# A second exponential for the masked weights of one head pair, in every other unit of a graph attention

## The chip, the cores and the metric

One core of a Trainium2 chip. The metric is the time of one execution on the device, in microseconds; each kernel is run several times and the median counts. All stages of the program, two network layers, lie in one launch.

## The reference, cut to what matters

The input is `x` (16 batches of 512 nodes with 128 features) and `adj` (16 x 512 x 512 integers, here 0 or 1). The first layer is an attention with relations, and its masked sums are what the change touches:

```python
scores = jnp.einsum('bhid,bhjd->bhij', q, k) / np.sqrt(dh)      # 8 heads of 16
attn = jax.nn.softmax(scores, axis=-1)
for r in range(Wv.shape[0]):                                      # 4 relations
    v_r = (src @ Wv[r] + bv[r]).reshape(Bb, Nn, h, dh).transpose(0, 2, 1, 3)
    mask = (adj_matrix == r)[:, None]
    out = out + jnp.einsum('bhij,bhjd->bhid', attn * mask, v_r)
x = _ln(src + attn_out, g1, beta1)                                # then a feed-forward block
```

The second layer is two graph attentions of one head with `jnp.where(adj > 0, e, NEG)`, NEG = -9e15, and a second feed-forward block.

## The kernel before, in words

The program has an attention stage (`attention`, some 750 us of the span), a general form of it that runs only when `adj` holds anything but 0 and 1, and `encoders`, the rest. The change is in `attention` alone. As `adj` has two values, the sum over relations is written as weights times `v` of relation 0, plus weights times mask times the difference of the two `v`.

A batch is worked in eight **units** (`UNITS`): unit `u` is four heads (`g = u // 4`) and one block of 128 key nodes (`jc = u % 4`) against all 512 query nodes. Each engine has its instructions in the order in which they stand in its own `step`, which runs over the units; the engines meet only at semaphores. `batches` calls `step` for the first batch, then twice in each turn of a hardware loop, then for the last three. Nothing else sets the order.

For one unit, in the names of the code and with the lines of the profile:

- PE, `scores` (L817): four matmuls, keys by queries, into `st_ps`, four PSUM banks of 512 columns, one for each head. Row maxima are subtracted in the same matmul, by extra rows of `q_stack` and `k_stack`. `scores` of the next unit reuses the four banks, so each pair of heads waits for `exp_done` of the unit before.
- ACT, `exp_pair` (L459): the exponential of two banks at a time into `probs`, 1,024 columns, twice a unit. `probs` and `masked` have two slots, by `u % 2`.
- DVE, `mask_unit` (L599): `masked` = `probs` times `maskT` for the first two heads.
- POOL, `mask_pair` (L345): the same for the last two heads. It waits for `mask_done`, that is for DVE's half of the same unit.
- PE, `gather` (L835), one unit later: four matmuls with `probs`, and after a few other instructions four with `masked`, all accumulating into `out_ps`.

The row maxima for later units take most of DVE's time: PE's `natural` (L804) makes plain scores in `nat_ps`, two banks, and DVE's `take_nat` (L568) reduces each; a bank is free for the next `natural` when its reduction is done (`nat_used`). When a head group has its maxima, DVE's `split_max` (L576 to L583) splits them into three bf16 parts, PE's `turn_max` (L769) transposes those, in units 3 and 7, and ACT (L431) and DVE (L589) copy the halves into `q_stack`.

Around the units run the preparations of the next batches. For the prediction these matter: ACT's `measure_adj` (L452) at the end of unit 1; PE's `turn_mask` (L761) in units 4 and 6 with ACT's copy of it (`take_mask`, L419); ACT's `make_neg` (L425), which turns the mask of the next batch into 0 or NEG in bf16, for the second layer, and SP stores it (`store_neg`); ACT's `take_rest` (L413) in unit 6 and then POOL's `split_rest` (L336), which makes the third bf16 part of the queries and keys of the batch after next.

Of the kernel before, what the change touches and what calls it, by code (L numbers as in the profile page):

```python
# [6 lines left out]
BF16 = mybir.dt.bfloat16  # L7
I32 = mybir.dt.int32
ALU = mybir.AluOpType
ACT = mybir.ActivationFunctionType  # L10
# [43 lines left out]
def attention(nc, B, x, adj, weights, attn_dram, neg_dram, part_dram, consts, ahead, flag, general):  # L54
# [24 lines left out]
    with phase(nc) as (ctx, sems):  # L79
# [21 lines left out]
        k_stack = [sb(f"k_stack{p}", [STACK, HEADS, N], BF16) for p in range(2)]  # L101
        v_stat = [sb(f"v_stat{p}", [P, CH, T, HEADS, 32], F32) for p in range(2)]
        maskT = [sb(f"maskT{p}", [P, R, CH, N], BF16) for p in range(2)]
        neg_out = sb("neg_out", [P, CH, N], BF16)
        row_max = sb("row_max", [P, HG, HPG, CH], F32)
        max_part = sb("max_part", [P, CH, HPG, MROWS], BF16)
        max_rest = sb("max_rest", [P, CH, HPG], F32)
# [48 lines left out]
        max_turned, max_ready, max2_ready = sem("max_turned"), sem("max_ready"), sem("max2_ready")  # L156
        st_done, exp_done, mask_done, gathered = sem("st_done"), sem("exp_done"), sem("mask_done"), sem("gathered")
        pool_mask_done = sem("pool_mask_done")
        out_ready, out_turned, den_ready, norm_ready = sem("out_ready"), sem("out_turned"), sem("den_ready"), sem("norm_ready")
        norm_turned, back_ready = sem("norm_turned"), sem("back_ready")  # L160
        wo_done, attn_ready, attn_stored = sem("wo_done"), sem("attn_ready"), sem("attn_stored")
# [4 lines left out]

        nats_of = [[2, 3], [4, 5], [6, 7], [0, 1], [2, 3], [4, 5], [6, 7], [0, 1]]
        NMASK = R * 2
        CASTS = R if general else CH

        block = ctx.enter_context(nc.Block())

        def nats_in(u, b, last):

            if u < CH - 1:
                return b, 0, 1, nats_of[u]
            return b + 1, 1, (1 if u == UNITS - 1 else 0), ([] if last else nats_of[u])

        def nat_count(n, g):

# [24 lines left out]
        def _(sp):  # L205
# [37 lines left out]
                    for t in range(2):  # L243
                        load_rows(nc.sync, p, slice(0, HEADS), t, stack_loaded)

            def store_neg(n):
                after(neg_ready, 2 * (n + 1))
                sp.dma_start(neg_dram[n], neg_out[:]).then_inc(neg_stored, 16)

            def store_attn(n):  # L250
                after(attn_ready, n + 1)
# [21 lines left out]
            def step(b, p, first=False, last=False, b2=True, b3=True):  # L273
                if not first:
                    store_attn(b - 1)
                if last:
                    load_late()
                elif not b2:
                    load_ahead()
                if b3:  # L280
                    load_x(b + 3)
                if b2:
                    load_adj(b + 2)
                    load_stacks(b + 2, p)
                if not last and not general:
                    store_neg(b + 1)

            load_x(1)
            load_stacks(0, 0)
            load_adj(1)  # L290
            load_x(2)
            if not general:
                store_neg(0)
            load_stacks(1, 1)
            batches(sp, step)
            store_attn(B - 1)
# [6 lines left out]
        def _(pool):  # L303
# [34 lines left out]
            def mask_pair(b, p, u, first):  # L338

                if not (first and u < 2):  # L340
                    pool.wait_ge(gathered, b * UNITS + u - 1)
                pool.wait_ge(exp_done, (b * UNITS + u + 1) * 2)
                pool.wait_ge(mask_done, b * UNITS + u + 1)
                pool.wait_ge(mask_ready, (b + 1) * NMASK)
                nc.gpsimd.tensor_tensor(  # L345
                    masked[:, u % 2, 2:4, :], probs[:, u % 2, 2:4, :],
                    maskT[p][:, 0, u % CH, :].rearrange("p (a n) -> p a n", a=1).broadcast_to([P, 2, N]),
                    ALU.mult).then_inc(pool_mask_done, 1)
# [29 lines left out]
            nc.gpsimd.tensor_tensor(ahead["beta1_b2"][:], ahead["cols"][:, 1:2], ahead["cols"][:, 4:5], ALU.add).then_inc(bias_ready, 1)  # L378
            pool.wait_ge(half_ready, 1)
            if not general:  # L380
                pool.wait_ge(mask_done, B * UNITS)
            pool.wait_ge(late_in, 16 * 4)
            pool.wait_ge(res_ready, 1)
            nc.gpsimd.tensor_tensor(late[:, 2], late[:, 2], ahead["bo_rows"][:].rearrange("p (a d) -> p a d", a=1).broadcast_to([P, CH, D]),
# [7 lines left out]
        def _(act):  # L392
# [28 lines left out]
            def make_neg(n, p, c):  # L421

                act.wait_ge(mask_ready, NMASK * n + c + 1)
                act.wait_ge(neg_stored, (n + 1) * 16)
                nc.scalar.activation(neg_out[:, 2 * c:2 * c + 2, :], maskT[p][:, 0, 2 * c:2 * c + 2, :], ACT.Copy,  # L425
                                     scale=-NEG, bias=NEG).then_inc(neg_ready, 1)

            def take_max(n, p, g):
# [26 lines left out]
            def exp_pair(b, u, pair, first=False):  # L455
                act.wait_ge(st_done, (b * UNITS + u) * 2 + pair + 1)
                if pair == 0 and not (first and u < 2):
                    act.wait_ge(gathered, (b * UNITS + u - 1) * R)
                nc.scalar.activation(probs[:, u % 2, 2 * pair:2 * pair + 2, :], st_ps[:, 2 * pair:2 * pair + 2, :],  # L459
                                     ACT.Exp, scale=SCALE).then_inc(exp_done, 1)  # L460

            take_x(0)
            take_qk(0, 0, misc[:])
            take_qk(0, 1, st_ps[:, 0, :])
# [23 lines left out]
            def step(b, p, first=False, last=False, b2=True, b3=True):  # L488
                for u in range(UNITS):
                    def exp_next(pair):  # L490
                        if u + 1 < UNITS:
                            exp_pair(b, u + 1, pair, first)
                        elif not last:
                            exp_pair(b + 1, 0, pair)

                    if u == 0 and not first:
                        take_out(b - 1, 1)
                    if u == 4:
# [43 lines left out]
        def _(dve):  # L542
# [125 lines left out]
            def step(b, p, first=False, last=False, b2=True, b3=True):  # L668
# [11 lines left out]

                for u in range(UNITS):
                    n, _, g, nats = nats_in(u, b, last)
                    early = nats and u % CH < CH - 1
                    half_of_maxima(u)
                    if general:
                        for k in nats:
                            take_nat(n, g, k)
                        maxima(u)
                        read_a(b, p, u, first, last)
                        read_b(b, p, u, first, last)  # L690
                        for r in range(R):
                            for pair in range(2):
                                mask_unit(b, p, u, pair, r, first)
                    else:
                        if early:
                            take_nat(n, g, nats[0])
                        if u > 0:
                            read_b(b, p, u - 1, first, last)
                        if last and u >= CH - 1:
                            mask_both(b, p, u)  # L700
                        else:
                            mask_unit(b, p, u, 0, 0, first)
                        if early:
# [36 lines left out]
        def _(pe):  # L740
# [63 lines left out]
                    nc.tensor.matmul(nat_ps[:, j, :], q_stack[p][0:KROWS, h, c * P:(c + 1) * P],  # L804
                                            k_stack[p][0:KROWS, h, :], start=True, stop=True).then_inc(nat_done, 1)

            def scores(b, p, u, first=False):

                g, jc = u // CH, u % CH
                for pair in range(2):  # L810
                    if jc == 0:
                        pe.wait_ge((max_ready, max2_ready)[pair], b * HG + g + 1)
                    if not (first and u == 0):
                        pe.wait_ge(exp_done, (b * UNITS + u - 1) * 2 + pair + 1)
                    for i in range(2):
                        h = g * HPG + 2 * pair + i
                        last = nc.tensor.matmul(st_ps[:, 2 * pair + i, :], k_stack[p][0:STACK, h, jc * P:(jc + 1) * P],  # L817
                                                q_stack[p][0:STACK, h, :], start=True, stop=True)
                    last.then_inc(st_done, 1)

            def gather(b, p, u, r, last=False):
# [6 lines left out]
                elif general:  # L828
                    pe.wait_ge(mask_done, ((b * UNITS + u) * R + r + 1) * 2)
                else:  # L830
                    pe.wait_ge(mask_done, b * UNITS + u + 1)
                    if not (last and u >= CH - 1):
                        pe.wait_ge(pool_mask_done, b * UNITS + u + 1)
                for i in range(HPG):
# [48 lines left out]
            def step(b, p, first=False, last=False, b2=True, b3=True):  # L883
                q = 1 - p
                for u in range(UNITS):
# [7 lines left out]
                    if have:  # L893
                        if pu % CH == 0:
                            pe.wait_ge(out_ready, pb * HG + pu // CH)
                        gather(pb, pp, pu, -1)
                    if u == 3:
                        turn_max(b, 1)
                    if u == 7 and not last:
# [11 lines left out]
                    if nats and not general and u % CH == 0:  # L911
                        natural(n, np_, g, nats[1])
                    if u + 1 < UNITS:
                        scores(b, p, u + 1)
                    elif not last:
                        scores(b + 1, q, 0)
                    if general:
# [1051 lines left out]
```

## Time and profile before

| | us |
|---|---|
| median of 3 runs | 1236.16 |
| lowest and highest run | 1231.58, 1237.74 |
| the execution profiled, its own time | 1237.07 |
| its span, first to last instruction | 1235.3 |
| PE busy in the span | 1104.0 (89%) |
| DVE busy | 973.3 (79%) |
| ACT busy | 750.6 (61%) |
| POOL busy | 631.8 (51%) |

The span lies 1.8 us under the execution's own time. Busy is the time in which an engine had an instruction under way; matmuls overlap, so a matmul's row is longer than what it adds to the stream, and distances from start to start tell that. PE's granted clock is 1.00 at 2.4 GHz and 0.50 at 1.2 GHz; its mean over the execution is 0.968. In a timeline row the bracket is the engine's idle time ahead of the row and the instruction that ended it.

### The profile page before, as it was taken

To read this page: it belongs to the slowest core of one execution; us is meant where nothing else is said; L and a number is where in the kernel's file an instruction comes from. 1 tells how busy PE (TensorE), PEld (TensorE's weight loads), DVE (VectorE), ACT (ScalarE), POOL (GpSimd) and SP (SyncE) were. 2 spreads that over 40 slices of the span, in tenths; PEclk is the share of its full clock that TensorE was granted. 3 is DMA by queue.
4 is the path that set the end of the run, shared out by engine and by line. 5 is a ranking of instruction groups with operands and counts; after the bars stand their busy time and mean duration, and the time that the engine had idled before them with its cause. 6 is when DMAs were issued, how large, how long until landed. Compare 5 with 4: busy or idle time off the path is not lost. (4 is left out here: it accounts for less than half of the span.)

```text
span 1235.3 us, 23225 instructions
## 1 busy us (share of the span) xinstructions
PE 1104.0 (89%) x7114; PEld 587.2 (48%) x7114; DVE 973.3 (79%) x2179; ACT 750.6 (61%) x1114; POOL 631.8 (51%) x458
## 2 busy tenths in 40 slices
PE   3889999899899899999999996999967999999985
PEld 1223233323323323323323322777756888888864
DVE  3888888888888888888888885555568899999952
ACT  3565676666666667667567563655646666666641
POOL 4466656655656666656565632556412444444442
PEclk7899999999999999999999997999988999999998
DMA  6635425534544552652652512223413233333220
GB/s 136 132 81 120 94 89 108 93 101 94 93 104 91 110 101 78 143 86 75 128 94 77 88 49 63 75 84 100 137 53 111 95 112 92 104 110 92 77 61 18
DMA packets 88377, 115.81 MB, mean 94 GB/s; under 512 B 9856, under 2 KB 61440, under 8 KB 88320
## 3 DMA queue, kind: packets, MB, share of 16 engines
q1 hardware_dynamic: 87280, 114.40, 38.0%
q10 hardware_dynamic: 1040, 0.72, 0.3%
q8 instruction: 27, 0.44, 0.2%
q14 instruction: 30, 0.25, 0.1%
HBM read 81.54 MB, written 33.55 MB: 93 GB/s over the span
## 5 line engine op out<-in xcount | busy, mean ns | idle before, releaser
L568 DVE TENSOR_REDUCE row_max_f<-nat_ps_f 128x1 f32<-128x512 f32 x512 | 326.9, 683 | 79.2 <-PE nat_ps_f L804 77.4
L345 POOL TENSOR_TENSOR masked_f<-probs_f,maskT_f 128x1024 f32<-128x1024 f32 x123 | 262.1, 2131 | 241.6 <-DVE masked_f L599 108.6
L459 ACT ACTIVATE probs_f<-st_ps_f 128x1024 f32<-128x1024 f32 x256 | 251.3, 1023 | 82.5 <-PE st_ps_f L817 81.4
L804 PE MATMUL nat_ps_f<-k_stack_f,q_stack_f 96*128 96x512 bf16 x512 | 168.3, 394 | 45.6 <-DVE row_max_f L568 24.3
L599 DVE TENSOR_TENSOR masked_f<-probs_f,maskT_f 128x1024 f32<-128x1024 f32 x123 | 170.6, 1387 | 0.5
L835 PE MATMUL out_ps_f<-masked_f,v_stat_f 128*32 128x512 f32 x1024 | 143.3, 610 | 0.5 <-DVE masked_f L610 0.5
L804 PEld LDWEIGHTS nat_ps_f<-k_stack_f,q_stack_f 96*128 96x128 bf16 x512 | 40.3, 98 | 217.6 <-DVE row_max_f L568 146.7
L835 PE MATMUL out_ps_f<-probs_f,v_stat_f 128*32 128x512 f32 x1024 | 138.6, 614 | 0.6 <-issue 0.2
L817 PE MATMUL st_ps_f<-q_stack_f,k_stack_f 108*128 108x512 bf16 x512 | 134.2, 381 | 0.3
L1594 ACT ACTIVATE g_E<-g_tm,g_neg_top 128x512 f32<-128x512 f32 x128 | 90.5, 710 | 17.3 <-DVE g_neg_top L1815 17.3
L326 POOL TENSOR_SCALAR adj_is_f<-adj_in_f 128x512 bf16<-128x512 int32 x64 | 95.3, 1490 | 3.3 <-DMA adj_in_f<-in_adj 3.3
L1810 DVE CUSTOM_DVE_ANT_0 g_tm<-g_tm,g_neg 128x512 f32<-128x512 f32 x128 | 95.7, 793 | 0.0
L1800 DVE SCALAR_TENSOR_TENSOR g_tm<-t_ff_ps,g_uv,g_a 128x512 f32<-128x512 f32 x128 | 87.0, 741 | 10.0 <-ACT g_a L1586 10.0
L817 PEld LDWEIGHTS st_ps_f<-q_stack_f,k_stack_f 108*128 108x128 bf16 x512 | 47.6, 98 | 61.0 <-issue 13.6
L1521 POOL TENSOR_TENSOR g_whs<-g_wh,g_inv_sums 128x520 f32<-128x520 f32 (+1 forms) x32 | 37.8, 1181 | 74.0 <-DVE g_inv_sums L1821 57.1
L1699 PE MATMUL t_ff_ps<-g_whs,g_E 128*128 128x130 f32 x512 | 65.0, 288 | 7.4 <-POOL g_whs L1521 7.4
L1285 PE MATMUL t_ff_ps<-t_yT,t_w 128*128 128x512 f32 x128 | 60.0, 613 | 10.4 <-SPq L1161 9.4
L1699 PEld LDWEIGHTS t_ff_ps<-g_whs,g_E 128*128 128x128 f32 x512 | 63.5, 204 | 7.8 <-POOL g_whs L1521 6.5
L1756 PE MATMUL t_y_ps<-g_w_ff,g_rT 128*128 128x128 f32 x512 | 65.7, 275 | 0.0
L1275 PE MATMUL t_y_ps<-t_w,t_gT 128*128 128x128 f32 x512 | 65.1, 275 | 0.0
L1714 PE MATMUL t_z_ps<-g_whs,g_E 128*128 128x128 f32 x512 | 65.0, 275 | 0.0
L1714 PEld LDWEIGHTS t_z_ps<-g_whs,g_E 128*128 128x128 f32 x512 | 62.3, 192 | 4.3 <-issue 4.3
(168 smaller groups left out, 1827.9 us busy)
## 6 DMA issues: line engine op xcount, KB each, us to landing
adj_in_f<-in_adj SPq DMA_DIRECT2D x16, 1024.0 KB, 5.2
g_neg<-neg SPq DMA_DIRECT2D x32, 512.0 KB, 3.4
part<-qk_part_f SPq DMA_DIRECT2D x16, 768.0 KB, 3.3
q_stack_f<-part SPq DMA_DIRECT2D x90, 128.0 KB, 4.3
k_stack_f<-part SPq DMA_DIRECT2D x90, 128.0 KB, 7.5
neg<-neg_out_f SPq DMA_DIRECT2D x16, 512.0 KB, 8.8
x_in_f<-in_x SPq DMA_DIRECT2D x16, 256.0 KB, 2.8
attn<-attn_sb_f SPq DMA_DIRECT2D x16, 256.0 KB, 2.0
```

Source lines behind the costliest of these rows:

```text
L326: nc.gpsimd.tensor_scalar(adj_is[:, rows], adj_in[:, rows], value, None, op).then_inc(adj_cast, 1)
L345: nc.gpsimd.tensor_tensor(masked[:, u % 2, 2:4, :], probs[:, u % 2, 2:4, :], maskT[p][:, 0, u % CH, :].rearrange("p (a n) -> p a n", a=1). ...
L459: nc.scalar.activation(probs[:, u % 2, 2 * pair:2 * pair + 2, :], st_ps[:, 2 * pair:2 * pair + 2, :], ACT.Exp, scale=SCALE).then_inc(exp_d ...
L568: nc.vector.tensor_reduce(row_max[:, g, k // 2, c:c + 1], nat_ps[:, j, :], AX_X, ALU.max).then_inc(nat_used, 1)
L599: nc.vector.tensor_tensor(masked[:, slot, 2 * pair:2 * pair + 2, :], probs[:, u % 2, 2 * pair:2 * pair + 2, :], maskT[p][:, r, u % CH, :]. ...
L804: nc.tensor.matmul(nat_ps[:, j, :], q_stack[p][0:KROWS, h, c * P:(c + 1) * P], k_stack[p][0:KROWS, h, :], start=True, stop=True).then_inc( ...
L817: last = nc.tensor.matmul(st_ps[:, 2 * pair + i, :], k_stack[p][0:STACK, h, jc * P:(jc + 1) * P], q_stack[p][0:STACK, h, :], start=True, s ...
L835: done = nc.tensor.matmul(out_ps[32 * i:32 * i + 32, :], v_stat[p][:, jc, t, g * HPG + i, :], src[:, i, :], start=(jc == 0 and t == 0), st ...
L1594: nc.scalar.activation(E[l][:, c, :], tm[l][:, p, c, :], ACT.Exp, bias=neg_top[l][:, p, c:c + 1], accum_out=sums[l][:, c:c + 1]).then_inc( ...
L1699: last = nc.tensor.matmul(w_parts[:, i // 2, i % 2, 0:D + 2], E[0][:, c, i * P:(i + 1) * P], whs[0][:, c, :], start=(c == 0), stop=(c == C ...
L1714: last = nc.tensor.matmul(o_ps[:, i, :], E[1][:, c, i * P:(i + 1) * P], whs[1][:, c, :], start=False, stop=(c == CH - 1))
L1810: nc.vector.tensor_tensor_reduce(out=tm[l][:, p, c, :], in0=tm[l][:, p, c, :], in1=neg[l][:, c, :], scale=1.0, scalar=LOWEST, op0=ALU.add, ...
```

## The change

In units 0, 2, 4 and 6 (`TWICE`; in the last batch 0 and 2) the first two heads' masked weights are no longer a product on DVE. After ACT has taken the plain exponential of these two banks, PE adds the negative mask to them, with two matmuls of the identity by `neg_out` that accumulate onto the scores (`mask_scores`), and ACT takes the exponential again, now straight into `masked` (`exp_masked`). A score with NEG added has the exponential 0. The next unit's scores of that pair wait for the second exponential (`act_mask_done`). POOL's half is as before, but in these units it no longer waits for DVE. `neg_out` has two buffers, since it is now read through the whole batch. The other units are as they were.

```diff
+        TWICE = () if general else (0, 2, 4, 6)
...
                 pool.wait_ge(exp_done, (b * UNITS + u + 1) * 2)
-                pool.wait_ge(mask_done, b * UNITS + u + 1)
+                if u not in TWICE:
+                    pool.wait_ge(mask_done, by_dve(b, u, False))
...
+            def exp_masked(b, u):
+
+                act.wait_ge(score_masked, by_act(b, u))
+                nc.scalar.activation(masked[:, u % 2, 0:2, :], st_ps[:, 0:2, :], ACT.Exp, scale=SCALE).then_inc(act_mask_done, 1)
...
+                    if u in TWICE and not (last and u >= CH - 1):
+                        exp_masked(b, u)
                     if u == 0 and not first:
                         take_out(b - 1, 1)
...
-                        else:
+                        elif u not in TWICE:
                             mask_unit(b, p, u, 0, 0, first)
...
+            def mask_scores(b, p, u):
+
+                pe.wait_ge(exp_done, (b * UNITS + u) * 2 + 1)
+                pe.wait_ge(neg_ready, 2 * b + 1 + (u % CH) // 2)
+                for i in range(2):
+                    last = nc.tensor.matmul(st_ps[:, i, :], ident_b[:], neg_out[p][:, u % CH, :], start=False, stop=True,
+                                            skip_group_check=True)
+                last.then_inc(score_masked, 1)
...
                     if not (first and u == 0):
                         pe.wait_ge(exp_done, (b * UNITS + u - 1) * 2 + pair + 1)
+                    if pair == 0 and before_in(b, u, last):
+                        pe.wait_ge(act_mask_done, by_act(*before_in(b, u, last)))
...
-                    pe.wait_ge(mask_done, b * UNITS + u + 1)
+                    if u in TWICE and not (last and u >= CH - 1):
+                        pe.wait_ge(act_mask_done, by_act(b, u))
+                    else:
+                        pe.wait_ge(mask_done, by_dve(b, u, last))
...
                         gather(pb, pp, pu, -1)
+                    if u in TWICE and not (last and u >= CH - 1):
+                        mask_scores(b, p, u)
                     if u == 3:
                         turn_max(b, 1)
```

How PE's order stands at the turn from unit 6 to the next batch, from the gather of unit 5 on. Before:

```order
L835 MATMUL out_ps_f<-probs_f,v_stat_f 32x512 x4
L804 MATMUL nat_ps_f<-k_stack_f,q_stack_f 128x512 x2
L835 MATMUL out_ps_f<-masked_f,v_stat_f 32x512 x4
L761 MATMUL misc_f<-ident_b,adj_is_f 128x128 x8
L817 MATMUL st_ps_f<-q_stack_f,k_stack_f 128x512 x4
L835 MATMUL out_ps_f<-probs_f,v_stat_f 32x512 x4
L769 MATMUL nat_ps_f<-ident_b,max_part_f 12x128 x8
L835 MATMUL out_ps_f<-masked_f,v_stat_f 32x512 x4
L804 MATMUL nat_ps_f<-k_stack_f,q_stack_f 128x512 x2
L817 MATMUL st_ps_f<-q_stack_f,k_stack_f 128x512 x4
L804 MATMUL nat_ps_f<-k_stack_f,q_stack_f 128x512 x2
```

And now, with the changed kernel's line numbers (L875 is the gather, L825 `natural`, L782 the mask's transposes, L854 the scores, L790 the maxima's):

```order
L875 MATMUL out_ps_f<-probs_f,v_stat_f 32x512 x4
L838 MATMUL st_ps_f<-neg_out_f,ident_b 128x512 x2
L825 MATMUL nat_ps_f<-k_stack_f,q_stack_f 128x512 x2
L875 MATMUL out_ps_f<-masked_f,v_stat_f 32x512 x4
L782 MATMUL misc_f<-ident_b,adj_is_f 128x128 x8
L854 MATMUL st_ps_f<-q_stack_f,k_stack_f 128x512 x4
L875 MATMUL out_ps_f<-probs_f,v_stat_f 32x512 x4
L790 MATMUL nat_ps_f<-ident_b,max_part_f 12x128 x8
L875 MATMUL out_ps_f<-masked_f,v_stat_f 32x512 x4
L825 MATMUL nat_ps_f<-k_stack_f,q_stack_f 128x512 x2
L854 MATMUL st_ps_f<-q_stack_f,k_stack_f 128x512 x4
L825 MATMUL nat_ps_f<-k_stack_f,q_stack_f 128x512 x2
```

The mask matmuls (L838) stand behind the gather of the unit before and ahead of everything else of unit 6; nothing else moved.

ACT's order at the same place, from the two exponentials of unit 6 on. Before:

```order
L459 ACTIVATE probs_f<-st_ps_f 128x1024 x2
L425 ACTIVATE neg_out_f<-maskT_f 128x1024
L419 ACTIVATE maskT_f<-misc_f 128x1024
L459 ACTIVATE probs_f<-st_ps_f 128x1024
L413 ACTIVATE qk_part_f<-qk_rest_f 128x1024
L431 ACTIVATE q_stack_f<-nat_ps_f 12x1024
L459 ACTIVATE probs_f<-st_ps_f 128x1024 x3
L425 ACTIVATE neg_out_f<-maskT_f 128x1024
```

And now (L473 is the plain exponential, L479 the second one, L433 the mask's copy, L427 and L445 stand for L413 and L431):

```order
L473 ACTIVATE probs_f<-st_ps_f 128x1024 x2
L439 ACTIVATE neg_out_f<-maskT_f 128x1024
L479 ACTIVATE masked_f<-st_ps_f 128x1024
L433 ACTIVATE maskT_f<-misc_f 128x1024
L473 ACTIVATE probs_f<-st_ps_f 128x1024
L427 ACTIVATE qk_part_f<-qk_rest_f 128x1024
L445 ACTIVATE q_stack_f<-nat_ps_f 12x1024
L473 ACTIVATE probs_f<-st_ps_f 128x1024 x3
L439 ACTIVATE neg_out_f<-maskT_f 128x1024
```

The second exponential of unit 6 came in between the making of the negative mask and the copy of the turned mask. In unit 2 it stands likewise behind the measuring of the adjacency (`adj_dist`):

```order
L466 ACTIVATE adj_dist_f,dist_sum_f<-adj_in_f 128x2048
L478 REGISTER_ALU
L479 ACTIVATE masked_f<-st_ps_f 128x1024
L454 ACTIVATE out_nT_f<-misc_f 128x512
L470 ISA
L473 ACTIVATE probs_f<-st_ps_f 128x1024
```

There it came in ahead of `take_back` (L440 before, L454 now) and of the exponentials of unit 3.

## Rows read from the trace of the kernel before

**Rows 1.** The page's busy times, share of the span and instructions of each engine.
```profile
PE 1104.0 (89%) x7114; PEld 587.2 (48%) x7114; DVE 973.3 (79%) x2179; ACT 750.6 (61%) x1114; POOL 631.8 (51%) x458
```

**Rows 2.** Busy time of each engine in one batch: stretch, length, busy, clock, DMA.
```profile
402.15:446.68 44.53, 41.19 (x260) 14.24 (x260) 38.30 (x59) 29.29 (x35) 27.13 (x14) 1.00 0.46 100
```

**Rows 3.** Waits from 100 to 800 us: engine, line, releaser, total us, times, longest.
```profile
PE nat_ps_f L804 <- DVE row_max_f L568: 20.2, 40, 1.1
...
PE nat_ps_f L769 <- DVE max_part_f L583: 14.2, 29, 0.8
...
PE nat_ps_f L804 <- ACT q_stack_f L431: 9.9, 28, 0.4
```

**Rows 4.** Durations of ACT's exponential (page) and DVE's mask (minimum, median, maximum).
```profile
L459 ACT ACTIVATE probs_f<-st_ps_f 128x1024 f32<-128x1024 f32 x256 | 251.3, 1023 | 82.5 <-PE st_ps_f L817 81.4
...
L599 DVE TENSOR_TENSOR masked_f<-probs_f,maskT_f x123: 1206/1215/2320, 50.0 to 729.0; 128x1024 f32<-128x1024 f32 x123
```

**Rows 5.** Timeline of PE in unit 0: start, duration, operation.
```profile
410.61 0.60 PE L804 MATMUL nat_ps_f<-k_stack_f,q_stack_f 96*128 96x512 bf16 x2
411.05 1.03 PE L817 MATMUL st_ps_f<-q_stack_f,k_stack_f 108*128 108x512 bf16 x4
...
412.65 0.39 PE L804 MATMUL nat_ps_f<-k_stack_f,q_stack_f 96*128 96x512 bf16 x1 [0.21 <-DVE row_max_f L568]
412.98 0.70 PE L753 MATMUL misc_f<-wv_f,xT_f 128*128 128x256 f32 x2
```

**Rows 6.** Timeline of DVE in unit 0.
```profile
411.31 1.28 DVE L568 TENSOR_REDUCE row_max_f<-nat_ps_f 128x1 f32<-128x512 f32 x2
```

**Rows 7.** Timeline of PE in units 2 and 3.
```profile
418.50 1.06 PE L835 MATMUL out_ps_f<-probs_f,v_stat_f 128*32 128x512 f32 x8
419.50 0.61 PE L804 MATMUL nat_ps_f<-k_stack_f,q_stack_f 96*128 96x512 bf16 x2
...
421.52 1.03 PE L817 MATMUL st_ps_f<-q_stack_f,k_stack_f 108*128 108x512 bf16 x4
422.39 0.68 PE L753 MATMUL misc_f<-wv_f,xT_f 128*128 128x256 f32 x2
423.00 1.06 PE L835 MATMUL out_ps_f<-probs_f,v_stat_f 128*32 128x512 f32 x8
424.36 0.44 PE L769 MATMUL nat_ps_f<-ident_b,max_part_f 128*12 128x128 bf16 x5 [0.29 <-DVE max_part_f L583]
```

**Rows 8.** Timeline of PE in units 6 and 7 and at the turn to the next batch.
```profile
443.55 0.62 PE L761 MATMUL misc_f<-ident_b,adj_is_f 128*128 128x128 bf16 x8
...
444.96 1.07 PE L835 MATMUL out_ps_f<-probs_f,v_stat_f 128*32 128x512 f32 x8
446.68 0.44 PE L769 MATMUL nat_ps_f<-ident_b,max_part_f 128*12 128x128 bf16 x5 [0.65 <-DVE max_part_f L583]
...
448.49 0.60 PE L804 MATMUL nat_ps_f<-k_stack_f,q_stack_f 96*128 96x512 bf16 x2 [0.34 <-ACT q_stack_f L431]
...
451.16 0.39 PE L804 MATMUL nat_ps_f<-k_stack_f,q_stack_f 96*128 96x512 bf16 x1 [1.10 <-DVE row_max_f L568]
```

**Rows 9.** Timeline of ACT: the end of unit 1, then units 6 and 7.
```profile
420.93 0.20 ACT L452 ACTIVATION_READ_ACCUMULATOR adj_dist_f<-adj_in_f 128x1 f32 x1
...
444.20 1.02 ACT L419 ACTIVATE maskT_f<-misc_f 128x1024 bf16<-128x1024 bf16 x1 [1.05 <-PE misc_f L761]
...
446.03 1.06 ACT L413 ACTIVATE qk_part_f<-qk_rest_f 128x1024 bf16<-128x1024 f32 x1
```

**Rows 10.** Timeline of POOL and of DVE in unit 7.
```profile
447.16 2.13 POOL L336 TENSOR_TENSOR qk_part_f<-qk_rest_f,qk_part_f 128x1024 bf16<-128x1024 f32 x1 [1.23 <-ACT qk_part_f L413]
...
448.06 2.32 DVE L599 TENSOR_TENSOR masked_f<-probs_f,maskT_f 128x1024 f32<-128x1024 f32 x1
```

**Rows 11.** Stretches of low granted clock, the first and last of four: columns as in rows 2.
```profile
135.70:139.10 3.40, 3.40 (x15) 0.53 (x18) 1.69 (x4) 0.64 (x1) 0.73 (x1) 0.50 0.40 111
...
541.90:545.30 3.40, 3.40 (x18) 0.33 (x10) 1.91 (x4) 0.00 (x0) 0.00 (x0) 0.50 0.60 108
```

More of the change, by code:

```diff
@@ L103, in attention @@
         maskT = [sb(f"maskT{p}", [P, R, CH, N], BF16) for p in range(2)]
-        neg_out = sb("neg_out", [P, CH, N], BF16)
+        neg_out = [sb(f"neg_out{p}", [P, CH, N], BF16) for p in range(2)]
         row_max = sb("row_max", [P, HG, HPG, CH], F32)
@@ L158, in attention @@
         pool_mask_done = sem("pool_mask_done")
+        score_masked, act_mask_done = sem("score_masked"), sem("act_mask_done")
         out_ready, out_turned, den_ready, norm_ready = sem("out_ready"), sem("out_turned"), sem("den_ready"), sem("norm_ready")
@@ L177, in nats_in, with by_dve, by_act @@
             return b + 1, 1, (1 if u == UNITS - 1 else 0), ([] if last else nats_of[u])
+        def by_dve(b, u, last):
+            if general:
+                return b * UNITS + u + 1
+            whole = UNITS - len(TWICE)
+            return b * whole + sum(1 for w in range(u + 1) if w not in TWICE or (last and w >= CH - 1))
+        def by_act(b, u):
+            return b * len(TWICE) + sum(1 for w in range(u + 1) if w in TWICE)
         def nat_count(n, g):
@@ L244, in load_stacks, with store_neg @@
                         load_rows(nc.sync, p, slice(0, HEADS), t, stack_loaded)
-            def store_neg(n):
+            def store_neg(n, p):
                 after(neg_ready, 2 * (n + 1))
-                sp.dma_start(neg_dram[n], neg_out[:]).then_inc(neg_stored, 16)
+                sp.dma_start(neg_dram[n], neg_out[p][:]).then_inc(neg_stored, 16)
             def store_attn(n):
@@ L285, in step @@
                 if not last and not general:
-                    store_neg(b + 1)
+                    store_neg(b + 1, 1 - p)
             load_x(1)
@@ L292, in _ @@
             if not general:
-                store_neg(0)
+                store_neg(0, 0)
             load_stacks(1, 1)
@@ L380, in _ @@
             if not general:
-                pool.wait_ge(mask_done, B * UNITS)
+                pool.wait_ge(mask_done, by_dve(B - 1, UNITS - 1, True))
             pool.wait_ge(late_in, 16 * 4)
@@ L424, in make_neg @@
                 act.wait_ge(neg_stored, (n + 1) * 16)
-                nc.scalar.activation(neg_out[:, 2 * c:2 * c + 2, :], maskT[p][:, 0, 2 * c:2 * c + 2, :], ACT.Copy,
+                nc.scalar.activation(neg_out[p][:, 2 * c:2 * c + 2, :], maskT[p][:, 0, 2 * c:2 * c + 2, :], ACT.Copy,
                                      scale=-NEG, bias=NEG).then_inc(neg_ready, 1)
@@ L805, in natural, with before_in, scores @@
                                             k_stack[p][0:KROWS, h, :], start=True, stop=True).then_inc(nat_done, 1)
-            def scores(b, p, u, first=False):
+            def before_in(b, u, last):
+                n, w = (b, u - 1) if u else (b - 1, UNITS - 1)
+                return (n, w) if w in TWICE and not (last and u and w >= CH - 1) and not (isinstance(n, int) and n < 0) else None
+            def mask_scores(b, p, u):
[5 more added lines that the diff above has]
+                last.then_inc(score_masked, 1)
+            def scores(b, p, u, first=False, last=False):
                 g, jc = u // CH, u % CH
@@ L913, in step @@
                     if u + 1 < UNITS:
-                        scores(b, p, u + 1)
+                        scores(b, p, u + 1, last=last)
                     elif not last:
```

## Prediction

> **What bounds the kernel now.** I read the busy times first [rows 1]: PE 89%, DVE 79%, ACT 61%, POOL 51%. The change touches only the attention, the first 750 us, so I cut out one batch of its steady loop, 402.15 to 446.68 [rows 2]: of 44.53 us PE is busy 41.19, DVE 38.30, ACT 29.29, POOL 27.13. PE is idle 3.3 us of it. The table of waits over the attention and its edges says on whom [rows 3]: 20.2 us on DVE's row maxima before L804, 14.2 on DVE's split of the maxima before L769, 9.9 on ACT's copy of the maxima. Over some 14 batches that is 2.4 us a batch on DVE and 0.7 on ACT. So PE sets the pace nearly everywhere, and DVE only at three places of a batch: unit 0, unit 3, and the turn from unit 7 to the next batch. What the change is worth is read at these places.
>
> **What is removed, added and moved.** In units 0, 2, 4 and 6:
>
> - DVE loses L599, 1.22 us on the median and up to 2.32 [rows 4], so 4.9 us a batch or more.
> - ACT gains a second exponential of the shape of L459, 1.02 us [rows 4], 4.1 us a batch. ACT has 15.2 us free [rows 2]; where it is late is looked at below.
> - PE gains two matmuls of 512 columns in bf16. The four score matmuls, of that size, start at 421.52 and their successor, L753, starts 0.87 later [rows 7], 0.22 each; so a pair costs 0.44, and four pairs **1.76 us a batch**. The lower bound is 0 (a pair that fits into a wait), the upper 0.60, a pair of L804 from its first start to its last end [rows 8].
> - POOL's share of a masked unit need not wait for DVE there and starts earlier. That frees nobody on PE: the gathers of masked weights show no idle on POOL.
> - The store of the negative mask alternates between two buffers; the DMAs stay the same in number, size and queue order, so I cost it at nothing. The double buffer is what lets PE read the mask while the next batch's is made.
>
> The Trainium skill (TensorE: Matmul & The Clock Gate, Back-to-back issue gap) gives about 131 ns per 512-column matmul in a stream of weight loads and matmuls. By it the four pairs would cost 1.05 us and not 1.76, and the total below would be some 9 us lower. The 0.87 us for four in this trace disagrees, and the trace decides.
>
> **A walk through one batch.** I carry PE's lateness S against the batch of before.
>
> Unit 0: the mask pair makes S 0.44. But here PE waited for DVE: after the scores at 411.05 it could have gone on at 411.92, yet the next pair of L804 had its second half start at 412.65 and L753 started at 412.98 [rows 5]. DVE's mask lay between the two pairs of maxima it waited for. Without that mask DVE waits for PE instead: L804 at 410.61 [rows 5] moves to 411.05, its first half ends 0.39 later, and DVE starts at 411.44 and not at 411.31 [rows 6]. So 0.31 of 0.44 is absorbed. S = 0.13.
>
> Unit 2: S = 0.57. The scores of unit 3 overwrite the banks that the second exponential reads, so they now wait for it. ACT gets to it only after measuring the adjacency, which ended at 421.13 [rows 9]; with S 0.13 that is 421.26, plus 1.02 gives 422.28 and the hand-over some 0.05. PE would be there at 421.52 + 0.57 = 422.09, and loses 0.24. S = 0.81.
>
> Unit 3: PE waited for the split of the maxima before L769 at 424.36; the gather before it began at 423.00, and such a gather takes 1.00 (418.50 to 419.50, all in [rows 7]), so the slack was 0.36. DVE, without its mask, and no longer held up by POOL's, which also starts earlier, is done well before. S = 0.45. The wait on ACT's copy, 0.40, only shifts.
>
> Units 4 and 6: 0.44 each and nothing to absorb it, since DVE's maxima there wait for PE's own matmuls, not for the mask. **S = 1.33** when PE turns the mask in unit 6.
>
> Unit 7: before, PE waited 0.65 for L769 at 446.68, then 0.34 for ACT at 448.49, then 1.10 for DVE at 451.16 [rows 8]. The first wait now goes: DVE's split, without its mask, is early. The second hangs on ACT, whose copy stands behind L413. And the last wait ends a chain: PE's mask transposes (443.55) release ACT's copy (444.20), then ACT runs an exponential and L413 (446.03), then POOL's L336 starts (447.16), and DVE's mask of unit 7, which began 0.90 later, took 2.32 and not 1.22 and ended only 1.09 after POOL [rows 8 to 10]: a tensor_tensor of DVE stands still while POOL runs one. All of that chain hangs on the transposes of unit 6, and so moves by the whole 1.33. DVE's own start moves less, as the 0.72 of slack before L769 is used up: L769 comes at 444.96 + 1.33 + 1.00 = 447.29, and 1.38 later, at 448.67, DVE reaches its mask. POOL starts at 447.16 + 1.33 = 448.49. POOL is still first, by 0.18, so DVE's mask ends 1.33 later than before, and PE's next maxima too. The second exponential of unit 6 falls into ACT's idle time of 1.05 before 444.20 [rows 9], shifted alike.
>
> So a batch grows by 1.76 - 0.31 + 0.24 - 0.36 = **1.33 us**. Thirteen batches have this pattern: 17.3. The first one has a DMA wait in unit 3 that swallows its first half: 0.9. The last two have no L336, and PE waits more on DVE there: 0.4 together. Sum **18.6 us**.
>
> **The clock.** After the wait at unit 7 PE's granted clock fell to 0.50, 1.2 GHz, for 3.4 us in four of the batches, each right behind the idle of 1.1 us: the first and the last are at 135.70 and 541.90 [rows 11], while the batch of [rows 2] stayed at 2.4 throughout. A fall costs up to 3.40 x 0.5 = 1.7. The idle there grows by some 0.7 (the wait on ACT, whose copy stands behind L413, and the last one), so I estimate two falls more, **3.4 us**.
>
> The execution profiled took 1237.07 us, its span 1235.3; 1237.07 + 18.6 + 3.4 = 1259.1. It stands 0.9 above the median of the runs, so I say **1258**.
>
> **The rivals.**
>
> *DVE gets in first at unit 7.* The margin of 0.18 is one hand-over or two. If DVE's mask starts first, it ends at 449.9 and not at 451.7, PE's wait of 1.10 is gone, but POOL's L336 and then its own mask of unit 7 start late, and PE waits for that mask in unit 0. By the same walk about 0.23 a batch remains: 3 us, with the ends 4, 1240. For it: the margin; against: POOL led by 0.90 before, and both ends of the race follow the same PE instructions.
>
> *DVE is the bound and PE fills up.* If all of PE's waits on DVE vanish, 20.2 + 14.2 = 34.4 us go against 62 pairs x 0.44 = 27.3: 7 us faster, 1229. This needs the chain at unit 7 to dissolve. The Trainium skill (Perfetto Trace Analysis, Identifying the Most-Contended Engine) says that matmul busy time is no measure of PE's distance from its limit and that the weight loads' share is one. Those are 14.24 of 44.53 here, so by that rule DVE, at 38.30, binds. Then PE's 41.19 + 1.76 [rows 2] is the floor, 1.58 less a batch, and some 22 us in all, 1215. Against: of the 3.3 us that PE idles, 1.10 and 0.34 stand behind chains that start on PE itself [rows 8].
>
> *The clock falls in every batch.* Ten falls more at 1.7, on the 18.6: 1272. It decides when the longer idle always brings the fall.
>
> *The change does less than it says*: were POOL still to wait for DVE in the even units, nothing on PE would move, as no gather waited for POOL; it gives the forecast again.
>
> **How the numbers follow.** Forecast 0.52, 1249 to 1266 (two falls fewer or four more, a pair at 0.35 to 0.50). DVE first 0.22, 1234 to 1246. DVE as the bound 0.17, 1215 to 1233. The clock 0.09. The likeliest range holds half; taking in the second case and the upper part of the third, down to 1230, leaves out about 0.2 on both sides: 1230 to 1267. Half a per cent, 6 us, is about what a measurement can tell from no change. Faster by more (under 1230): 0.15. Slower by more (over 1242): the forecast, the clock and the edge of the second case less what I may have mis-sized, 0.60. Same: 0.25.
>
> **What would show it.** The batch's period 45.9 and not 44.53; PE's waits before L769 gone but the one on DVE's maxima at unit 7 still there, over 1.1; DVE's mask of unit 7 still at 2.3 us behind POOL's L336; PE busy 1.7 us more a batch; a wait of about 0.2 before the scores of unit 3. I am wrong if that mask takes 1.2 us, or if the pairs show no time of their own.

## The result and the profile after

The changed kernel takes **1261.15 us** (median of 4 runs, 1260.8 to 1264.3) against 1236.57 of the kernel before beside it: 1.0215 times, 95% interval 1.0193 to 1.0237, so it is slower, by some 2%. The execution profiled took 1264.3, the longest of the four; its span is 1262.6. In the changed kernel's lines L875 is the gather, L825 `natural`, L854 the scores, L838 the added mask matmuls, L479 the second exponential, L790 the transposes of the maxima, L620 DVE's mask, L349 POOL's `split_rest` (L336 before).

The page's busy times and the groups of the two engines that changed places, the form as in [rows 1, 4]:

```profile
PE 1138.1 (90%) x7238; PEld 604.2 (48%) x7238; DVE 893.7 (71%) x2117; ACT 812.5 (64%) x1176; POOL 628.3 (50%) x458
...
L479 ACT ACTIVATE masked_f<-st_ps_f 128x1024 f32<-128x1024 f32 x62 | 63.8, 1029 | 36.4 <-PE st_ps_f L838 36.4
L620 DVE TENSOR_TENSOR masked_f<-probs_f,maskT_f 128x1024 f32<-128x1024 f32 x61 | 100.9, 1654 | 0.5
```

The change does what it says: 62 masks left DVE, 62 exponentials came to ACT, and PE has 124 instructions more. DVE's 61 masks that stay have a mean of 1654 ns, though: the mask of unit 7 has grown. Its spread (minimum, median, maximum), where [rows 4] had a maximum of 2320:

```profile
L620 DVE TENSOR_TENSOR masked_f<-probs_f,maskT_f x61: 1209/1215/3133, 55.9 to 750.7; 128x1024 f32<-128x1024 f32 x61
```

Two batches cut out, columns as in [rows 2]; the second holds a fall of the clock, and below it stand two such falls by themselves:

```profile
469.06:514.82 45.76, 42.60 (x272) 15.29 (x276) 33.19 (x56) 33.27 (x39) 27.02 (x15) 1.00 0.48 97
374.14:421.48 47.34, 44.17 (x268) 15.35 (x269) 33.19 (x56) 33.27 (x39) 27.02 (x15) 0.96 0.43 94
...
422.50:425.90 3.40, 3.40 (x16) 0.63 (x12) 1.41 (x3) 1.02 (x1) 3.35 (x2) 0.52 0.66 109
514.70:518.10 3.40, 3.40 (x13) 0.63 (x12) 0.85 (x3) 0.70 (x2) 3.40 (x3) 0.51 0.46 116
```

DVE's share of a batch is down from 38.30 to 33.19, and the batch has become longer all the same: 45.76 with the clock at full speed, against 44.53 in [rows 2]. With a fall it is 47.34. From one `split_rest` to the next, over the twelve batches of the loop, a batch without a fall takes 44.5 to 44.8 before and 45.6 to 45.8 after, one with a fall 45.8 to 46.0 and 47.1 to 47.4. **The loop of the kernel before has 4 falls, that of the changed kernel 10.** The means over the loop are 45.04 and 46.86.

PE's waits in the table of waits (100 to 825 us), as in [rows 3]:

```profile
PE nat_ps_f L825 <- DVE row_max_f L589: 19.9, 27, 1.3
PE nat_ps_f L825 <- ACT q_stack_f L445: 17.7, 28, 0.9
```

The row on the split of the maxima, 14.2 us before, is gone. The wait on ACT's copy has grown from 9.9 to 17.7, and the one on DVE's maxima has stayed. Where, the timeline of PE shows at the turn from unit 7, to be read against [rows 8]:

```profile
414.70 1.06 PE L875 MATMUL out_ps_f<-probs_f,v_stat_f 128*32 128x512 f32 x8
415.60 0.44 PE L790 MATMUL nat_ps_f<-ident_b,max_part_f 128*12 128x128 bf16 x5
...
418.00 0.60 PE L825 MATMUL nat_ps_f<-k_stack_f,q_stack_f 96*128 96x512 bf16 x2 [0.94 <-ACT q_stack_f L445]
418.44 1.13 PE L854 MATMUL st_ps_f<-q_stack_f,k_stack_f 108*128 108x512 bf16 x4
420.88 0.39 PE L825 MATMUL nat_ps_f<-k_stack_f,q_stack_f 96*128 96x512 bf16 x1 [1.31 <-DVE row_max_f L589]
421.48 0.39 PE L825 MATMUL nat_ps_f<-k_stack_f,q_stack_f 96*128 96x512 bf16 x1 [0.21 <-DVE row_max_f L589]
```

PE comes to L790 without a wait, 0.90 behind the start of the gather ahead of it and not 1.72 as in [rows 8], and then stands 0.94 for ACT and 1.31 for DVE: 2.46 in all with the last 0.21, where it stood 2.30 before (0.65, 0.34, 1.10, 0.21). POOL and DVE at the same time, as in [rows 10]:

```profile
416.90 2.12 POOL L349 TENSOR_TENSOR qk_part_f<-qk_rest_f,qk_part_f 128x1024 bf16<-128x1024 f32 x1 [2.91 <-ACT qk_part_f L427]
```
```profile
416.98 3.13 DVE L620 TENSOR_TENSOR masked_f<-probs_f,maskT_f 128x1024 f32<-128x1024 f32 x1
420.14 2.48 DVE L589 TENSOR_REDUCE row_max_f<-nat_ps_f 128x1 f32<-128x512 f32 x4
```

DVE starts 0.08 behind POOL and ends at 420.11, 1.09 behind POOL's end at 419.02, exactly as before. Starting earlier has bought DVE nothing; it only stands longer. The Trainium skill (SBUF — State Buffer, Who interferes with whom) says that a DVE instruction with two inputs in SBUF and a GpSimd instruction that reads SBUF exclude each other for a whole instruction, and that whichever is issued first goes ahead. The two rows agree. So does the reduction behind them, of which the section says that on this chip it never contends: from 420.19 on POOL runs its mask beside it, and the four take 0.62 each, against 1.28 for two in [rows 6].

### The profile page after: what moved, and what is told of

It is laid out like the page before. It is cut to its first block and busy times, and to the rows that moved or that the text cites. A ratio compares the mean times of both kernels' runs of the same rounds, so it can differ in the third digit from the quotient of the medians.

```text
span 1262.6 us, 23563 instructions
## 1 busy us (share of the span) xinstructions
PE 1138.1 (90%) x7238; PEld 604.2 (48%) x7238; DVE 893.7 (71%) x2117; ACT 812.5 (64%) x1176; POOL 628.3 (50%) x458
## 5 line engine op out<-in xcount | busy, mean ns | idle before, releaser
L473 ACT ACTIVATE probs_f<-st_ps_f 128x1024 f32<-128x1024 f32 x256 | 251.4, 1024 | 77.9 <-PE st_ps_f L854 76.8
L825 PE MATMUL nat_ps_f<-k_stack_f,q_stack_f 96*128 96x512 bf16 x512 | 170.6, 400 | 54.0 <-DVE row_max_f L589 23.6
L875 PE MATMUL out_ps_f<-masked_f,v_stat_f 128*32 128x512 f32 x1024 | 144.8, 616 | 0.5 <-DVE masked_f L631 0.5
L875 PE MATMUL out_ps_f<-probs_f,v_stat_f 128*32 128x512 f32 x1024 | 141.1, 624 | 0.5
L825 PEld LDWEIGHTS nat_ps_f<-k_stack_f,q_stack_f 96*128 96x128 bf16 x512 | 46.4, 100 | 189.1 <-DVE row_max_f L589 94.8
L854 PE MATMUL st_ps_f<-q_stack_f,k_stack_f 108*128 108x512 bf16 x512 | 134.8, 382 | 1.5 <-ACT masked_f L479 1.1
L620 DVE TENSOR_TENSOR masked_f<-probs_f,maskT_f 128x1024 f32<-128x1024 f32 x61 | 100.9, 1654 | 0.5
L479 ACT ACTIVATE masked_f<-st_ps_f 128x1024 f32<-128x1024 f32 x62 | 63.8, 1029 | 36.4 <-PE st_ps_f L838 36.4
L854 PEld LDWEIGHTS st_ps_f<-q_stack_f,k_stack_f 108*128 108x128 bf16 x512 | 46.6, 98 | 65.0 <-issue 15.2
```

What stands on the lines that cost most here:

```text
L620: nc.vector.tensor_tensor(masked[:, slot, 2 * pair:2 * pair + 2, :], probs[:, u % 2, 2 * pair:2 * pair + 2, :], maskT[p][:, r, u % CH, :]. ...
L875: done = nc.tensor.matmul(out_ps[32 * i:32 * i + 32, :], v_stat[p][:, jc, t, g * HPG + i, :], src[:, i, :], start=(jc == 0 and t == 0), st ...
```

## The experiments

Ten kernels were run, each timed against the kernel before on the same chip (1234.9 to 1236.0 there). I name them by what they do.

**Without the added matmuls.** PE's mask matmuls are left out of the changed kernel, and the wait on them, so the first two heads of the even units are not masked; the second exponential stays.

```diff
-                act.wait_ge(score_masked, by_act(b, u))
...
             def mask_scores(b, p, u):
-                pe.wait_ge(exp_done, (b * UNITS + u) * 2 + 1)
-                pe.wait_ge(neg_ready, 2 * b + 1 + (u % CH) // 2)
-                for i in range(2):
-                    last = nc.tensor.matmul(st_ps[:, i, :], ident_b[:], neg_out[p][:, u % CH, :], start=False, stop=True,
-                                            skip_group_check=True)
-                last.then_inc(score_masked, 1)
+                pass
```

> The change without TensorE's 124 matmuls that add the negative mask; the second exponential stays and is taken of unmasked scores, so the first two heads of the even units are not masked in this run. Theory (the added matmuls are what lengthens the batch, in units 4 and 6 above all): TensorE turns the mask of unit 6 as early as before the change, the batch is back at 44.5 to 44.8 us and the clock falls about 4 times and not 10: 1234 to 1240 us. Rival 1 (the second exponential and the waits on it cost it): the time stays at 1255 us or more. Rival 2 (VectorE was the bound): with VectorE relieved and TensorE not loaded, 1222 us or less.

Measured: 1230.84, ratio 0.9952 (0.9934 to 0.9971). This lies 3 us under the range of my theory and 9 above that of the rival in which DVE was the bound. The matmuls are what lengthens the batch, which is 44.3 to 44.5 without them. That is some 0.2 under the kernel before: so much DVE's relief gives, less the wait for the second exponential. The price of the second exponential shows as a wait before the scores, 6.0 us in 14 times:

```profile
PE nat_ps_f L824 <- DVE row_max_f L588: 19.9, 27, 1.3
PE nat_ps_f L824 <- ACT q_stack_f L445: 15.6, 28, 0.8
...
PE st_ps_f L848 <- ACT masked_f L478: 6.0, 14, 0.5
```

The two waits of the turn are there as in the changed kernel, 1.31 and 0.81, yet the clock falls in 2 batches of the loop, not 10.

**Without the second exponential.** The matmuls stay, and the gather reads the plain weights for these heads, so they are again not masked.

```diff
-                    if u in TWICE and not (last and u >= CH - 1):
-                        exp_masked(b, u)
...
-                    if pair == 0 and before_in(b, u, last):
-                        pe.wait_ge(act_mask_done, by_act(*before_in(b, u, last)))
...
-                                            src[:, i, :], start=(jc == 0 and t == 0), stop=(jc == CH - 1 and t == R))
+                                            (probs[:, u % 2] if r >= 0 and i < 2 and u in TWICE and not (last and u >= CH - 1) else src)[:, i, :], start=(jc == 0 and t == 0), stop=(jc == CH - 1 and t == R))
```

> The change with the added matmuls but without the second exponential and without the waits on it; TensorE's second gather of the even units reads the plain weights of the first two heads, so those are not masked in this run. Theory: the only wait on the second exponential is the one before the scores of unit 3, about 0.15 us a batch, and it is spent before the chain at unit 7: 1257 to 1262 us. Rival 1 (the exponential costs it): 1245 us or less.

Measured: 1258.67, ratio 1.0191 (1.0173 to 1.0208), inside. The exponential costs some 2.5 us, and the matmuls are what is left of the loss. There are ten falls, as with it.

**`split_rest` behind POOL's mask of unit 7**, in the kernel before and in the changed one: POOL then lets DVE's mask go first.

```diff
-                    if u == 6 and b2:
+                    if u == 7 and b2:
                         split_rest(b + 2)
```

> The kernel before, with one step of GpSimd moved: the third part of queries and keys (L336) comes behind its mask of unit 7 and not ahead of it. Nothing is left out. Theory (at the turn of a batch VectorE's mask of unit 7 stands still behind L336, and TensorE waits 1.1 us for it): that mask takes 1.2 us, TensorE's wait of 1.10 shrinks to about 0.2, the batch to 43.4, and with the wait go most of the falls of the clock: 1212 to 1222 us. Rival (the wait comes back in the next unit, as GpSimd's own mask of unit 7 or L336 then is late): 1230 us or more.

> The changed kernel with the same step of GpSimd moved; nothing is left out. Theory: VectorE's mask of unit 7 takes 1.2 us and not 3.1, TensorE's wait of 1.31 goes and the clock falls seldom: 1262 - 14 x 1.5 - 8 x 1.6 = about 1227, 1221 to 1233 us. The added matmuls still cost here, so it stays 5 to 14 us behind the same edit made on the kernel before. Rival (the change pays once the chain at unit 7 is gone, as VectorE is then the bound): it is as fast as that kernel or faster.

Measured: 1253.07 in the kernel before (ratio 1.0147, 1.0125 to 1.0169) and 1268.25 in the changed one (1.0251, 1.0224 to 1.0279). Both expectations of a gain fell. The wait came back, as the first one's rival had it, though not in the next unit. The first half of the theory was right: DVE's mask of unit 7 takes 1.23 now, and PE's last wait of the turn shrinks from 1.10 to 0.21. But in the kernel before PE stands in unit 3 instead, for a transfer:

```profile
424.99 0.44 PE L769 MATMUL nat_ps_f<-ident_b,max_part_f 128*12 128x128 bf16 x5 [0.30 <-DVE max_part_f L583]
...
428.38 0.60 PE L804 MATMUL nat_ps_f<-k_stack_f,q_stack_f 96*128 96x512 bf16 x2 [1.92 <-DMA k_stack_f<-part]
```

`split_rest` makes the last part of the stacks that are stored, loaded and needed in unit 3. It started at 408.75 here, 16.2 before L769; in the kernel before at 402.64, 21.7 before the L769 of [rows 7]. Those waits come to 28.1 us in 14 batches (37.0 in the changed kernel, up to 3.5), more than the turn had to give. All falls of the loop, 5 in this kernel and 12 in the changed one, now stand behind them. I had not looked at what is late next when this instruction moves.

**Unit 7 alone.** The second exponential in the one unit whose mask POOL stops, nothing left out: `TWICE` is (7,), and ACT takes the second exponential ahead of its copy of the maxima.

```diff
-        TWICE = () if general else (0, 2, 4, 6)
+        TWICE = () if general else (7,)
...
                     if u == 6 and b2:
                         take_rest(b + 2)
+                    if u == 6 and u + 1 in TWICE and not last:
+                        exp_masked(b, u + 1)
```

> The second exponential in unit 7 alone, set on ScalarE right behind its part of the queries and keys (L413) and ahead of its copy of the maxima; VectorE masks the even units again. Nothing is left out. Theory (only the mask that stands still behind L336 is on the path; the added pair then fits into TensorE's wait of 0.65 before the maxima are turned): TensorE's wait of 1.10 goes, ScalarE's copy of the maxima comes 0.8 later, a batch without a fall of the clock takes 43.6 to 43.9 us and not 44.5 to 44.8: 1218 to 1230 us. Rival (any such unit costs TensorE 0.44 and more): 1240 us or more.

Measured: **1218.3**, ratio 0.986 (0.984 to 0.9881), faster than both kernels. The turn in its timeline of PE, then DVE's two instructions there:

```profile
391.29 0.60 PE L838 MATMUL st_ps_f<-neg_out_f,ident_b 128*128 128x512 bf16 x2 [0.17 <-ACT probs_f L473]
...
394.27 0.60 PE L825 MATMUL nat_ps_f<-k_stack_f,q_stack_f 96*128 96x512 bf16 x2 [0.97 <-ACT q_stack_f L445]
394.71 1.13 PE L854 MATMUL st_ps_f<-q_stack_f,k_stack_f 108*128 108x512 bf16 x4
395.68 0.76 PE L825 MATMUL nat_ps_f<-k_stack_f,q_stack_f 96*128 96x512 bf16 x2
```
```profile
392.48 0.70 DVE L610 COPY q_stack_f<-nat_ps_f 12x1024 bf16<-12x1024 bf16 x1 [0.81 <-PE nat_ps_f L790]
394.69 2.69 DVE L589 TENSOR_REDUCE row_max_f<-nat_ps_f 128x1 f32<-128x512 f32 x4 [1.52 <-PE nat_ps_f L825]
```

DVE is free 1.52 before the maxima come, and PE's wait on it at the turn is gone, though the wait on ACT's copy is now 0.97. PE stands 1.14 at the turn, not 2.30. The batch is 43.7 to 43.9, and the clock does not fall in the loop at all.

**The scores of unit 0 made twice** in the changed kernel: four matmuls more a batch, of the same values.

```diff
-                    for i in range(2):
+                    for i in range(2) if u or first else (0, 1, 0, 1):
```

> The changed kernel; TensorE makes the scores of unit 0 of each batch twice, four matmuls or 0.87 us more, in the wait of 1.31 for VectorE's maxima. Nothing is left out. Theory (the wait there lets the clock fall): the wait is 0.44, a batch without a fall is as long as in the changed kernel, 45.6 to 45.8, and the clock falls at most 4 times and not 10: 1244 to 1256 us, faster with more work. Rival (the falls don't hang on that wait): 1259 us or more.

Measured: 1245.79, ratio 1.0078 (1.0054 to 1.0102): with 0.87 us *more* work a batch it is 15.4 us faster than the changed kernel by the medians. The filler stands in front of the last wait of the turn, which takes it up:

```profile
410.24 1.89 PE L854 MATMUL st_ps_f<-q_stack_f,k_stack_f 108*128 108x512 bf16 x8
412.68 0.39 PE L825 MATMUL nat_ps_f<-k_stack_f,q_stack_f 96*128 96x512 bf16 x1 [0.55 <-DVE row_max_f L589]
```

The wait falls to 0.55, no batch has a fall, and each takes 45.6 to 45.8, the same as a batch of the changed kernel without a fall. So what the falls cost, some 15 us for ten, is off, and the rest stands.

**Units 0 and 2 alone, units 4 and 6 alone** (`TWICE`).

> The change in units 0 and 2 alone. Nothing is left out. Theory: unit 0 gives back most of its pair, unit 2 gives back at the turning of the maxima in unit 3 what its pair and the wait on the second exponential take; a batch without a fall grows by 0.2 to 0.4 us over 44.5 to 44.8: 1236 to 1250 us by the number of falls. Rival (each pair costs the same): +0.5 us a batch, half of the change's cost, as for units 4 and 6.

> The change in units 4 and 6 alone. Nothing is left out. Theory: nothing there waits for VectorE, both pairs go into the chain at unit 7 in full, a batch without a fall grows by 0.8 to 0.9 us: 1246 to 1262 us by the number of falls. Rival (each pair costs the same): +0.5 us a batch, as for units 0 and 2.

Units 0 and 2: 1241.29, ratio 1.0048 (1.0033 to 1.0063), inside. A batch without a fall takes 44.8 to 45.0, 0.2 to 0.3 more than before; 3 falls. Units 4 and 6: one of four runs took 1253.03, inside the range; the other three, of which one was profiled, took 1272 to 1275, so no ratio is given. In the profiled one the only batch of the loop without a fall takes 45.33, the 0.8 more that was expected. All others have a fall, eleven of them 6.8 us long:

```profile
420.10:426.90 6.80, 6.39 (x21) 1.25 (x22) 4.66 (x7) 1.98 (x3) 1.99 (x2) 0.51 0.77 168
```

So the first two pairs are nearly absorbed and the last two are paid in full, 0.25 + 0.8 = 1.05. The clock comes on top, in a number that I could not foresee; why three runs took 20 us more than the fourth, of which there is no trace, is not known.

**The same filler in the kernel before**, for its time without falls:

> The kernel before, with the four score matmuls of unit 0 of each batch made twice (0.87 us more on PE a batch, the same values). My theory: the falls of the clock in the kernel before, four in its loop at some 1.3 us each, follow the idle of PE around the turn from unit 7 to the next batch; the filler stands in that idle, so the wait of 1.10 on DVE's maxima shrinks to 0.2 to 0.3, the batch stays at 44.5 to 44.8, the falls go, and the time is 1229 to 1233, 3 to 7 below the kernel before. The changed kernel with the same filler (1245.8) then stands 14 to 16 above it, which is the change without the clock: 14 batches of 1.06. Rival: the filler costs what it takes, 0.87 x 14 = 12 us, and the falls stay: 1245 to 1249.

Measured: 1232.24, ratio 0.9974 (0.996 to 0.9989), inside; no fall in the loop, 44.61 a batch, and the wait of 1.10 is 0.34. The changed kernel with its filler stands 13.6 us above it, just under the 14 to 16 expected.

**Units 0 and 7**, unit 7 placed as in the run of unit 7 alone:

> The masked weights of unit 0 and unit 7 from ACT (in unit 7 with the second exponential ahead of the copy of the maxima, as in the run of unit 7 alone), no others. My theory: unit 0 absorbs 0.2 to 0.3 of its pair's 0.44 as it did in the changed kernel, so the batch is 43.8 to 44.1 against 43.7 of unit 7 alone, no falls: 1219 to 1225. Rival: with DVE's mask of unit 0 gone, DVE reaches the maxima of units 0 and 1 earlier and PE, now free of the wait at unit 7, gains more than the pair costs: 1212 to 1218.

Measured: 1223.34, ratio 0.9902 (0.9879 to 0.9925), inside the range of my theory. A batch takes 43.8 to 44.0, so the pair of unit 0 costs 0.17 of its 0.44. What PE gained from DVE's earlier arrival there stayed under the pair's cost, against the rival, and unit 7 alone stays the best of these.

## Why the prediction came out right, and which of its terms did not

The forecast of 1258 stood 3 us under the result, and its range held it; two of its terms missed in opposite directions, and one margin nearly did.

**The batch, predicted +1.33: about +1.06.** I compared the batch from 469.06, which has no fall, with [rows 5 to 8], start by start. The pairs cost 0.43 to 0.45 each, as [rows 7] had said: a pair at 470.14 has its successor start at 470.58. The figure of the Trainium skill (TensorE: Matmul & The Clock Gate, Back-to-back issue gap), 131 ns for such a matmul, is not borne out here; 220 is. Unit 0 absorbed 0.28 (0.31 predicted). The wait for the second exponential before the scores of unit 3 was 0.14, not 0.24, since the exponential began inside the tail of the instruction ahead of it (rows of the batch before it, at full clock):

```profile
436.93 0.20 ACT L466 ACTIVATION_READ_ACCUMULATOR adj_dist_f<-adj_in_f 128x1 f32 x1
437.02 1.03 ACT L479 ACTIVATE masked_f<-st_ps_f 128x1024 f32<-128x1024 f32 x1
```

And unit 3 gave back 0.46, not 0.36. I had taken 1.00 for the gather ahead of L769, from one with another successor; ahead of these transposes it takes 0.90 when PE does not wait, as the rows of 414.70 and 415.60 show. A further 0.08 was made up between the scores of unit 3 and that gather. So 1.75 - 0.28 + 0.14 - 0.08 - 0.46 = 1.07. The lateness in unit 6 then passed to the last wait of the turn in full, 1.05, as the walk said. The two runs with the filler, with no falls in either, measure it by itself: 45.66 against 44.61 a batch, and 1.0078 against 0.9974 of the kernel before, some 13 us. The term predicted was 18.6: over-sized, by 4 to 6, of which the give-back in unit 3 and the wait before it are 2.6 (13 batches at 0.20).

**The clock, predicted 2 falls more and 3.4 us: 6 more and about 11.** This is the term that failed. I had read rightly where the falls stand and that the turn's idle would grow, though by 0.16 (2.30 to 2.46) and not by 0.7, and I took the number of falls to grow in some proportion to it. No such proportion holds: the idle grew by less than a quarter of what I had said, and the falls by three times as many, from 4 to 10. Ten falls at 15.4 us in all, by the run with the filler, against some 3 for the four of the kernel before by its own: 12; from the distances of batches with and without a fall, 10 x 1.6 - 4 x 1.3 = 10.8. With 14 batches at 1.05 this gives 14.7 + 10.8 = 25.5, against 24.6 by the medians and 27.2 between the two executions profiled, in which the falls are counted. The changed kernel's other three runs are 2.9 to 3.5 us shorter than the profiled one, so some two falls fewer at 1.6 may be its usual number; that is an estimate. So the step on the clock was too small by some 7 us and the step on the batch too large by 4 to 6. That the two errors nearly cancel is luck, and the total owes its closeness to it.

**The turn of unit 7, predicted as a chain that PE itself hangs on:** shown. The wait on the split went, the one on ACT's copy grew by 0.60, the last one stayed, since POOL came first. The margin was 0.08, not 0.18. The mask of 2.3 that I said one would see was a slip against my own walk: with DVE stopped from 0.18 behind POOL's start on, it gives about 3.0, and 3.13 was measured. That PE's last wait there hangs on DVE's one mask in this chain, the run of unit 7 alone shows: with that mask away, the wait goes, and 0.9 us a batch with it. The reverse edit, POOL's instruction moved out of the way, removed the wait too, and lost it again to a transfer; so it does not speak against the chain.

**The rivals.** *DVE gets in first* did not happen, by 0.08. *DVE is the bound* fell: DVE lost 5.1 us a batch (4.9 or more was predicted), and the batch grew. The Trainium skill (Perfetto Trace Analysis, Identifying the Most-Contended Engine) would have named DVE, at 38.30 of 44.53 against PE's weight loads at 14.24; the trace disagrees in this loop: with 5.1 us less on DVE the batch grew by 1.06, and shrank by only 0.2 where the matmuls were left out. What PE still waits for DVE, it waits at the turn, behind a chain that starts on PE. *The clock falls in every batch* was nearer than its chance of 0.09 said: it happened in 10 of some 14. *The change does less than it says* gave the forecast's own time; the trace rules it out, as POOL's masks of units 2 and 4, at 388.15 and 399.80, start right behind the instruction ahead of them and wait for nobody.

## What to carry to other kernels

Moving work off an engine gains where that engine ends a wait, and elsewhere little or nothing. Find that place in the timeline first: here it was one mask in eight, stopped by POOL's tensor_tensor, and the second exponential in that unit alone gave 1.4%, where in four other units it lost 2.2%. When an instruction is moved out of a conflict, follow its output to the next reader, through its transfers. And where the clock falls behind an idle stretch in some batches, treat the number of falls as a wide unknown of its own: here it went from 4 to 10 in the executions profiled while the idle ahead of them grew by 0.16 us.

## What the runs showed of the chip that I had not expected

More work can be faster. The idle of PE at the turn, from the brackets of its rows, and the falls in the loop's batches, each counted in one profiled execution, stand as follows:

| kernel | idle at the turn, us | falls in the loop |
|---|---|---|
| unit 7 alone | 1.14 | 0 |
| units 0 and 7 | 1.37 | 0 |
| before, scores of unit 0 twice | 1.54 | 0 |
| changed, scores of unit 0 twice | 1.70 | 0 |
| without the added matmuls | 2.3 | 2 |
| before | 2.30 | 4 |
| units 0 and 2 | 2.30 | 3 |
| changed | 2.46 | 10 |
| without the second exponential | 2.46 | 10 |
| units 4 and 6, a run of 1272 us | 2.45, and 2.24 where a fall takes in the last wait | 13 |

Each fall takes the granted clock from 2.4 GHz to 1.2, at the end of this idle or just behind it, mostly for 3.4 us; eleven with units 4 and 6 and two without the second exponential last 6.8. By and large less idle at this place goes with fewer falls. Filling it, with matmuls that compute nothing new, ended them in both kernels, and the times of all runs of the two fillers, 1244.0 to 1246.2 and 1230.4 to 1234.7, agree: this is shown. The two runs with `split_rest` moved are not in the table, as their falls stand in unit 3. What makes one batch fall and the next, with the same idle to the hundredth, not, stays open, and so does why units 4 and 6 alone had the most in that run.
